# Differential attention: order of the heads' work on four engines, with four probability buffers

**Trace summary.** The page is one execution under the profiler, slowest core; times in us unless marked ns, Lnnn a source line. Parts: engine busy times, 40 slices in busy tenths (PEclk is TensorE's granted clock), DMA queues, the critical chain, the costliest instruction groups (busy, mean ns, idle before and its releaser), DMA issues. The chain is left out here.

```text
span 961.7 us, 16203 instructions
## 1 busy us (share of the span) xinstructions
PE 678.4 (71%) x3980; PEld 493.5 (51%) x3982; DVE 673.2 (70%) x1967; ACT 405.2 (42%) x1190; POOL 343.9 (36%) x349
## 2 busy tenths in 40 slices
PE   4799997528888797206789696987554888888710
PEld 2366567427777685104445353543443777777600
DVE  4666664776666675395598989898577676667548
ACT  2443532333333333103279697989233333333310
POOL 1001100135776777301320202000023677777720
PEclk9989997559999999757969898999755999999965
DMA  9999000114777742646900000000011477773264
GB/s 301 316 354 322 0 1 1 47 29 136 224 222 217 230 145 90 241 156 184 255 0 1 1 1 0 0 1 1 0 48 33 149 230 225 228 227 121 94 269 156
DMA packets 126449, 126.38 MB, mean 131 GB/s; under 512 B 10968, under 2 KB 115689, under 8 KB 124354
## 3 DMA queue, kind: packets, MB, share of 16 engines
q1 hardware_dynamic: 114114, 93.05, 31.0%
q0 software_dynamic: 12288, 32.78, 10.5%
HBM read 89.62 MB, written 36.96 MB: 132 GB/s over the span
## 5 line engine op out<-in xcount | busy, mean ns | idle before, releaser
L844 POOL DMA_INDIRECT moe_xg<-xn_rows,moe_row x128 | 141.4, 1104 | 67.4 <-issue 57.0
L861 POOL DMA_INDIRECT plane_rows<-moe_y,moe_add_row x128 | 135.4, 1058 | 55.3 <-issue 31.6
L933 PE MATMUL moe_bank<-all_ring,moe_xgT 128*128 (+1 forms) x512 | 150.9, 420 | 0.0
L1022 ACT ACTIVATE moe_act_g<-moe_bank 128x128 f32<-128x128 f32 x128 | 35.5, 277 | 220.5 <-PE moe_bank L933 220.5
L1507 ACT ACTIVATE diff_prob<-diff_p_s,diff_neg_max 128x256 f32<-128x256 f32 x256 | 120.9, 533 | 1.3 <-DVE diff_neg_max L1606 1.3
L1163 DVE TENSOR_SCALAR moe_xgT<-moe_bank 128x256 f32<-128x256 f32 x128 | 53.9, 421 | 78.3 <-PE moe_bank L923 77.6
L913 PE MATMUL moe_bank<-moe_cols_now,moe_hot 128*128 128x6 bf16 x1024 | 78.0, 199 | 34.2 <-DVE moe_cols_now L1120 34.1
L933 PEld LDWEIGHTS moe_bank<-all_ring,moe_xgT 128*128 128x128 f32 x512 | 96.4, 209 | 8.0
L913 PEld LDWEIGHTS moe_bank<-moe_cols_now,moe_hot 128*128 128x128 bf16 x1024 | 79.5, 162 | 37.3 <-DVE moe_pos L1108 21.1
L923 PE MATMUL moe_bank<-all_cf,moe_xg 128*128 128x128 f32 x256 | 54.7, 298 | 56.7 <-DMA moe_xg<-xn_rows,moe_row 56.6
L1115 DVE TENSOR_TENSOR moe_hot<-all_cb,moe_pos 128x1024 bf16<-128x1024 bf16 x128 | 87.7, 686 | 0.3
(11 more groups left out here) (231 smaller groups left out, 1258.9 us busy)
## 6 DMA issues: line engine op xcount, KB each, us to landing
all_ring<-in_L_ffn_w_gate_dram SPq DMA_DIRECT2D x128, 128.0 KB
all_ring<-in_L_ffn_w_up_dram SPq DMA_DIRECT2D x128, 128.0 KB
all_ring<-in_L_ffn_w_down_dram SPq DMA_DIRECT2D x32, 512.0 KB
plane_rows<-all_zero SPq DMA_DIRECT2D x16, 1024.0 KB, 10.8
moe_ranks<-plane_rows SPq DMA_DIRECT2D x16, 1024.0 KB, 6.9
xn_rows<-moe_xn SPq DMA_DIRECT2D x2, 1024.0 KB, 5.2
moe_xg<-xn_rows,moe_row POOLq DMA_INDIRECT x128, 5.3
plane_rows<-moe_y,moe_add_row POOLq DMA_INDIRECT x128, 3.0
```

The lines of the kernel that those rows point to most:

```text
L844: pool.indirect_dma_start(xg[k][:, :], None, table[:, :], bass.IndirectOffsetOnAxis(ap=row[k // FIN][:, k % FIN:k % FIN + 1], axis=0), bou ...
L861: pool.indirect_dma_start(planes[:, :], bass.IndirectOffsetOnAxis(ap=add_row[k // FIN][:, k % FIN:k % FIN + 1], axis=0), y[k % NY][:, :], ...
L933: last = pe.matmul(p_gu[k % 2][:, 0:2 * F], xgT[k % 2][:, c, :], g.ring[:, ds(slot, 1), c * 2 * F:(c + 1) * 2 * F].rearrange("p e f -> p ( ...
```

**Starting point.**

| | us |
|---|---|
| Median of 3 runs (lowest, highest) | 969.46 (960.8, 971.12) |
| The profiled execution's own time | 963.49 |
| Its span | 961.7 |
| TensorE busy | 678.4 (71%) |
| VectorE busy | 673.2 (70%) |
| ScalarE busy | 405.2 (42%) |
| GpSimd busy | 343.9 (36%) |

**Reference program.**

```python
def _L0_attn_b_ref(x, Wq, Wk, Wv, Wo, lambda_q1, lambda_k1, lambda_q2, lambda_k2, gamma):
    ...
    q = _rope_interleaved(q, cos, sin)
    k = _rope_interleaved(k, cos, sin)
    ...
    s1 = jnp.einsum('bthd,bshd->bhts', q1, k1) * scale
    p1 = jax.nn.softmax(s1, axis=-1)
    o1 = jnp.einsum('bhts,bshd->bthd', p1, v)
    s2 = jnp.einsum('bthd,bshd->bhts', q2, k2) * scale
    p2 = jax.nn.softmax(s2, axis=-1)
    o2 = jnp.einsum('bhts,bshd->bthd', p2, v)
    ...
    attn = o1 - lam * o2
    rms = jax.lax.rsqrt(jnp.mean(attn * attn, axis=-1, keepdims=True) + EPS)
    attn = attn * rms * gamma
    attn = attn * (1.0 - LAMBDA_INIT)
    attn = attn.reshape(b, t, H * 2 * HD)
    return attn @ Wo.T
```

**Modification.** The number of probability buffers goes from two to four. VectorE takes the maximum of head h+2 between the two halves of the mix of head h, no longer after both. GpSimd's lower parts of the split come in sixteen small pieces in heads 2 to 9, and its weighing by gamma in two, in heads 12 and 13, each released when the first half of the mix is done. TensorE's order within a head goes from split turn, values, mix turn, scores to scores, mix turn, split turn, values. The split's groups are turned in heads 5, 6, 8, 9, 11, 12, 14 and 15, no longer in 8 to 15. ScalarE copies the turned mix of head h-2, no longer that of h-1, and does so ahead of the split's copy.

```diff
-SPLIT_STEPS = (1, 3)
+SPLIT_STEPS = (0, 1)
+TURN_STEPS = (5, 6, 8, 9, 11, 12, 14, 15)
+NPROB = 4
+WEIGH_STEPS = (12, 13)
...
-        prob = [m.sb(f"prob{k}", [P, 2, 2, SEQ]) for k in range(2)]
+        prob = [m.sb(f"prob{k}", [P, 2, 2, SEQ]) for k in range(NPROB)]
...
-        o = m.sb("o", [P, NT, D])
+        o = ln.xn
...
# gpsimd
-                def split_lower(b, kind):
-                    high, low, src = split_parts(b, kind)
+                def split_lower(b, pair, t, kind):
+                    high, low, src = split_piece(b, kind, pair, t)
                     pool.wait_ge(s.split_step, 2 * b + kind + 1)
                     pool.sem_inc(s.pool_gate, 1)
-                    pool.tensor_tensor(low, src, high, ALU.subtract).then_inc(s.split_ready, 1)
...
+                    pool.tensor_tensor(low, src, high, ALU.subtract).then_inc(s.low_ready, 1)
+
+                def max_begins(b, h):
+                    pool.wait_ge(s.half_ready, AH * b + h + 1)
+                    pool.sem_inc(s.pool_gate, 1)
+
+                def steps(b, first=False, last=False):
+                    pad_values(b, 0)
+                    pad_values(b, 1)
+                    for h in range(AH):
+                        if 2 <= h < 2 + NG and not last:
+                            max_begins(b, h)
+                            for kind in range(2):
+                                split_lower(b + 1, (h - 2) // 2, h % 2, kind)
+                        if h in WEIGH_STEPS and not first:
+                            max_begins(b, h)
+                            weigh_outputs(b - 1, WEIGH_STEPS.index(h))
...
# tensor, sequence
-                        if h >= AH - NG and not last:
-                            split_turn(b + 1, h - (AH - NG), p_w)
-                        if not (first and h < 2):
-                            values_of(*((b, h - 2) if h >= 2 else (b - 1, AH + h - 2)))
-                        if not (first and h == 0):
-                            turn_mix(*before)
                         if h + 2 < AH:
                             scores_of(b, h + 2)
                         elif not last:
                             scores_of(b + 1, h + 2 - AH)
-                        if h == 2 and not first:
+                        if not (first and h == 0):
+                            turn_mix(*before)
+                        if h in TURN_STEPS and not last:
+                            split_turn(b + 1, TURN_STEPS.index(h), p_w)
+                        if not (first and h < 2):
+                            values_of(*((b, h - 2) if h >= 2 else (b - 1, AH + h - 2)))
+                        if h == 3 and not first:
                             turn_outputs(b - 1)
...
# scalar
-                    if not (isinstance(n, int) and n < 2):
-                        act.wait_ge(s.mix_ready, n - 1)
+                    if not (isinstance(n, int) and n < NPROB):
+                        act.wait_ge(s.mix_ready, n - NPROB + 1)
...
                     for h in range(AH):
                         exps_of(b, h)
-                        if h == 1 and not first:
+                        if not (first and h < 2):
+                            copy_mix(*((b, h - 2) if h >= 2 else (b - 1, AH + h - 2)))
+                        if h == 2 and not first:
                             copy_outputs(b - 1)
-                        if h >= AH - NG and not last:
-                            copy_split(b + 1, h - (AH - NG), p_w)
-                        if not (first and h == 0):
-                            copy_mix(*((b, h - 1) if h else (b - 1, AH - 1)))
-                        if h == 6 and not first:
+                        if h in TURN_STEPS and not last:
+                            copy_split(b + 1, TURN_STEPS.index(h), p_w)
+                        if h == 7 and not first:
                             squares_of(b - 1)
...
# vector
                         ratio_of(b, h)
-                        if h == 4 and not first:
-                            outputs_of(b - 1)
-                        if h == 8 and not first:
-                            sums_of(b - 1)
-                        mix_of(b, h)
+                        mix_of(b, h, 0)
                         if h + 2 < AH:
                             max_of(b, h + 2)
                         elif not last:
                             max_of(b + 1, h + 2 - AH)
+                        mix_of(b, h, 1)
+                        if h == 4 and not first:
+                            outputs_of(b - 1)
+                        if h == 10 and not first:
+                            sums_of(b - 1)
                         if h in SPLIT_STEPS and not last:
                             split_upper(b + 1, SPLIT_STEPS.index(h))
```

More of the change, by code:

```diff
@@ L1261, in differential_attention @@
         s.inv_step, s.ratio_ready, s.qk_ready, s.inv_kept_ready = m.new_sems("inv_step", "ratio_ready", "qk_ready", "inv_kept_ready")
-        s.sum_ready, s.finite_ready = m.new_sems("sum_ready", "finite_ready")
+        s.sum_ready, s.finite_ready, s.half_ready, s.low_ready = m.new_sems("sum_ready", "finite_ready", "half_ready", "low_ready")
         def first_groups(n):
@@ L1274, in split_parts, with split_piece @@
             return high, low, src.unsqueeze(2).to_broadcast([P, 2 * NQ, 2, HD])
+        def split_piece(b, kind, pair, t):
+            some = slice(2 * pair * GROUP, 2 * (pair + 1) * GROUP)
+            out = split[:, kind, t, some, :, :]
+            low = out[:, :, 2:4, :] if kind == 0 else out[:, :, 1::2, :]
+            src = qk[:, kind, ds(2 * b + t, 1), some.start * HD:some.stop * HD].rearrange("p t (q d) -> p (t q) d", d=HD)
+            high = out[:, :, 0, :]
+            return high.unsqueeze(2).to_broadcast([P, 2 * GROUP, 2, HD]), low, src.unsqueeze(2).to_broadcast([P, 2 * GROUP, 2, HD])
         with nc.Block() as block:
@@ L1289, in _, with weigh_outputs @@
             def _(pool):
-                def weigh_outputs(b):
+                def weigh_outputs(b, t):
                     pool.wait_ge(s.o_ready, b + 1)
                     pool.sem_inc(s.pool_gate, 1)
-                    pool.tensor_tensor(o[:, ds(2 * b, 2), :].rearrange("p t (h d) -> p (t h) d", d=2 * HD),
-                                       o_now[:, :, :, :].rearrange("p t h d -> p (t h) d"),
-                                       gamma[:, :].unsqueeze(1).to_broadcast([P, 2 * AH, 2 * HD]),
+                    pool.tensor_tensor(o[:, ds(2 * b + t, 1), :].rearrange("p t (h d) -> p (t h) d", d=2 * HD),
+                                       o_now[:, t, :, :],
+                                       gamma[:, :].unsqueeze(1).to_broadcast([P, AH, 2 * HD]),
                                        ALU.mult).then_inc(s.o_weighed, 1)
@@ L1306, in pad_values @@
                                          src[:, :, :, a, :]).then_inc(s.v_padded, 1)
-                def split_lower(b, kind):
-                    high, low, src = split_parts(b, kind)
+                def split_lower(b, pair, t, kind):
+                    high, low, src = split_piece(b, kind, pair, t)
                     pool.wait_ge(s.split_step, 2 * b + kind + 1)
                     pool.sem_inc(s.pool_gate, 1)
-                    pool.tensor_tensor(low, src, high, ALU.subtract).then_inc(s.split_ready, 1)
-                pool.sem_inc(s.o_weighed, 1)
+                    pool.tensor_tensor(low, src, high, ALU.subtract).then_inc(s.low_ready, 1)
[13 more added lines that the diff above has]
+                            weigh_outputs(b - 1, WEIGH_STEPS.index(h))
+                pool.sem_inc(s.o_weighed, 2)
                 pool.memset(v_pad[:, :, :, :, :], 0.0).then_inc(s.v_zero, 1)
@@ L1320, in _ @@
                 pool.wait_ge(s.v_ready, NT)
[L1321 to L1324, removed]
+                steps(0, first=True)
                 with pool.Fori(1, BATCH - 1) as b:
[L1326 to L1334, removed]
+                    steps(b)
+                steps(BATCH - 1, last=True)
+                for t in range(2):
+                    weigh_outputs(BATCH - 1, t)
             @block.tensor
@@ L1351, in split_turn @@
                 def split_turn(b, group, into):
-                    pe.wait_ge(s.split_ready, 2 * b + 2)
-                    if not isinstance(b, int) or b > 0:
+                    if isinstance(b, int) and b == 0:
+                        pe.wait_ge(s.split_ready, 2)
+                    else:
+                        pe.wait_ge(s.low_ready, 2 * NG * (b - 1) + 4 * (group // 2) + 4)
                         pe.wait_ge(s.splitT_ready, NG * b + group)
-                    elif group >= 2:
+                    if isinstance(b, int) and b == 0 and group >= 2:
                         pe.wait_ge(s.splitT_ready, group - 1)
@@ L1502, in exps_of @@
                     act.wait_ge(s.max_ready, n + 1)
-                    if not (isinstance(n, int) and n < 2):
-                        act.wait_ge(s.mix_ready, n - 1)
+                    if not (isinstance(n, int) and n < NPROB):
```

(17 more changed lines are left out.)

**Effect.** The edit cost 1.6% of the run time.

| | before, us | after, us |
|---|---|---|
| Median (lowest, highest), 4 runs each | 967.24 (960.8, 971.12) | 982.65 (977.12, 984.17) |
| Ratio, 95% interval | 1 | 1.0156 (1.0084 to 1.0228) |
| Profiled execution: own time, span | 963.49, 961.7 | 984.17, 982.4 |

What follows compares the result with a forecast made beforehand. VectorE, ScalarE and TensorE were taken as nearly full in the head loop, ScalarE setting the pace in split heads. 35 us lost less 15 gained, +20, less VectorE's catching up, +17: 986 us, range 972 to 1003.

Steps and rivals of the forecast that it cites:

- The main cause: At 24 split copies, ScalarE idles because TensorE turns the split behind scores awaiting the last exponential; 35 us lost.
- The size of the wait: In heads with a split copy, ScalarE idles 1.4 to 1.5 us; heads go from 2.8 to about 4.3 us.
- a falling clock: TensorE's clock falling in the gaps would add to the loss; no size given.
- The gain: VectorE's mix and clamp no longer wait on GpSimd: about 5 us per middle sequence, 4 first, 1 last; 15 us.
- 1 us of gain: Last of the four sequences: its share of the 15 us from ending the waiting between GpSimd and VectorE.
- Four probability buffers: In the loop over heads, they free ScalarE of a wait that hardly shows.
- Spreading the split turns: Over heads 5 to 15 it does not help, since each wait is inside its own head.
- 3 for VectorE catching up: VectorE catches up a little in the gaps, lowering the net loss from +20 to +17 us.
- The other side: TensorE's turns hidden, engines packed at about 42 us a sequence against 50, near 948 us; faster by over 1%: 0.14.

**Why the forecast came close, and which of its terms were off.**

**The main cause, as forecast.** The forecast said that ScalarE would idle at each of 24 copies of a turned split, since TensorE now turns the split behind scores that wait for the very exponentials that ScalarE does just before the copy. That is the measured cause. ScalarE waited 36.3 us at these 24 copies, and not at all before. With only the split turn put back to the front of TensorE's head, the wait fell to 4.8 us and the kernel to 946.2 us, 0.9751 (0.9716 to 0.9786) of the kernel before, against 1.0156 with the change as made. The place of one call costs 1.0156 - 0.9751, 4% or 39 us; between the two medians (982.65 and 946.22) it is 36 us, between the two profiled executions 37. Moved alone in the kernel before, the same call made it 4.4% slower. With the split turn ahead of the mix turn, but still behind the scores, the wait was 19.7 us and the time 960.7. The page "PSUM — Partial Sum Buffer" of the Trainium skill (section "Engine vs sequencer instructions") says that ScalarE's queue is strictly first in, first out, and that matmuls start and complete in program order; in these traces no copy and no exponential passed the waiting one.

**The size of the wait: right in sum, partly by luck.** Forecast were 1.4 to 1.5 us a copy, 35 us in all; 36.3 were measured, but put together otherwise. At full clock a copy waited 1.12 to 1.22 us, since matmul groups of 0.50 and 0.66 us start 0.43 and 0.49 us apart, and the sum of their whole lengths was too long. 24 of these make 27 us. Six copies waited 2.29 us, in stretches where TensorE's clock was halved, 1.16 us more each, 7 us in all. Three waited 0.6 to 0.7 us longer, the first of each sequence; two of these, 1.74 us each, have the same length with the split turn put back, since there the turn waits for VectorE to read the outputs out of its PSUM buffer. The forecast named a falling clock, and did not price it. So a chain taken too long and a clock left out cancelled.

**The gain, too small: 15 us forecast, 24 measured** (970.7 us times 1 - 0.9751, with the split turn put back). The profiled executions put it lower, at 19 us over the four sequences (194.7 to 176.0 us); the one of the kernel before was a fast one, 963.5 us against a median of 970.7. More plainly wrong was the cause. The forecast gave all of the gain to GpSimd's work no longer stretching the mix and the clamp of the squares on VectorE. The stretching did go: a pair of mix halves had taken 2.95 or 1.87 us beside GpSimd's work against 0.88 undisturbed, the clamp 1.94 us against 0.43. But that alone, with the orders of TensorE and ScalarE as before, brought 0.55% (0.2% to 0.9%), 5 us: the second half of the mix comes later by the maximum in between, and ScalarE waited for its turned copy 39 times, 24.9 us. With the orders of TensorE and ScalarE changed too (the mix copied two heads late and turned behind the scores, the values last) those waits are 1.7 us in 4. Which of these moves is needed was not tried one by one, nor what they bring without VectorE's part; four buffers are not needed for it (next paragraph). This is the step that failed: busy time saved on VectorE was counted as time saved, and the new orders of the other two engines were given no gain. It shows in the last sequence, where no split is turned: 1 us of gain was forecast, 5.8 measured (45.19 to 39.37), and none with the orders of before (45.79).

**What was said not to matter.** Four probability buffers: with two and the split turn at the front 947.4 us, with four 946.2, no difference. Spreading the split turns over heads 5 to 15: with them in heads 8 to 15 the changed kernel took 1.0105 of before against 1.0156; it did not help.

**The sum.** Forecast 35 - 15 = 20, less 3 for VectorE catching up; measured 39 - 24 = 15 us by the ratios, and 37 - 17 = 21 by the profiled executions (946.9, 963.5 and 984.2 us). No row shows the 3 us by themselves. So the cost was close, the gain came from another source than forecast, and the difference came out near the forecast partly by luck. The other side was priced at 948 us, for the case that TensorE's turns are hidden, and the kernel in which they are took 946; it had been put together from 42 us for a sequence, and the middle ones took 44.6.

**What to carry to other kernels.**

When engines with in-order queues work in a loop, follow each copy back through its producer's queue: if ahead of it stands an instruction that waits for work the copying engine does just before, the two engines idle in turn. Here another head for the work did not help (1.0105 of before against 1.0156), a shorter chain behind that wait helped in part (0.9905), and a place ahead of it helped most (0.9751). Judge the pieces of a reordering together: the maximum moved into the mix, with GpSimd's work in small pieces, was worth 0.5% alone, and 2.5% with the orders of TensorE and ScalarE changed to match. One misplaced call can hide such a gain entirely.

**What the runs showed of the hardware.**

In these traces TensorE's granted clock fell after heads in which it had waited for another engine; no run shows that the waits alone bring it down. The stretch of the changed kernel from 617 to 628.3 us, which came after two heads with TensorE idle 1.53 us in each, and with VectorE, ScalarE and GpSimd none the slower, has a mean granted clock of 0.55:

```profile
611.00:617.00 6.00, 4.45 (x28) 2.58 (x28) 4.30 (x9) 4.87 (x17) 1.53 (x4) 0.99 0.00 0
617.00:628.30 11.30, 9.14 (x34) 5.22 (x34) 5.53 (x13) 6.71 (x25) 1.97 (x5) 0.55 0.00 0
```

That is the lower of the two levels, 1.2 GHz, for nearly all of it, and the chain through TensorE then costs 1.16 us more a head. It is not tied to one place, nor to a number of such heads: with the split turns in heads 8 to 15 the kernel had two copies that waited 2.29 us, not six, and its third sequence had five heads with 1.53 us idle one after another before a split turn ran at the lower level (1.06 us). With the split turn ahead of the mix turn, a chain 0.44 us shorter, the clock stayed at 1.00 through the last three sequences. The kernel before had such falls as well: in 8 us TensorE was busy 3.54 us, beside GpSimd's subtraction and the stretched mix, and in the next 4.7 us its granted clock was 0.52. With only VectorE's and GpSimd's part of the change its last three sequences had 1.00. With the split turn alone moved behind the scores in the kernel before, the mean clock of the second sequence was 0.70 and the move cost 19.2 us there, nearly twice the 10.2 of the third, where the clock held at 0.94. The page "TensorE: Matmul & The Clock Gate" of the Trainium skill (its Part 1, on the HAM clock gate) says that a monitor of how busy the array has been sets the clock to one of two levels. The trace agrees: the granted clock was 0.99 or 1.00 over stretches beside one of 0.55, and all but the first copy of each sequence waited either 1.12 to 1.22 or 2.29 to 2.30 us.
